# One tile of 64 columns in place of two tiles of 32 in a sequential recurrence

## The edit

The two calls for 32 outputs each become one call for 64, in the recurrence's product and in the fill, and the idle matmuls use 64 columns of the array. The number of streamed columns in each call stays as it was: 16 for a product, 40 for a fill part, 512 or 256 for an idle matmul.

```diff
@@ fill_input
-            for c in range(2):
-                last = pe.matmul(acc[c * 32:(c + 1) * 32, t0:t0 + FILL_T, h * HB:(h + 1) * HB], wsc[h][:, c * 32:(c + 1) * 32],
-                                 stage[j][:, t0:t0 + FILL_T, :], start=(part == 0), stop=True, skip_group_check=True)
-            return last
+            return pe.matmul(acc[:, t0:t0 + FILL_T, h * HB:(h + 1) * HB], wsc[h], stage[j][:, t0:t0 + FILL_T, :],
+                             start=(part == 0), stop=True, skip_group_check=True)
 
         def keep_clock(pe, n):
-            pe.matmul(PS[2][0:32, 0:n], idle[:, 0:32], idle[:, 0:n], start=True, stop=True)
+            pe.matmul(PS[2][0:64, 0:n], idle[:, 0:64], idle[:, 0:n], start=True, stop=True)
@@ the recurrence
-                        for c in range(2):
-                            last = pe.matmul(PS[s][c * 32:(c + 1) * 32, t * B:(t + 1) * B], vt[:, c * 32:(c + 1) * 32],
-                                             prev, start=False, stop=True, skip_group_check=True)
-                        last.then_inc(step_mm, 1)
+                        pe.matmul(PS[s][0:64, t * B:(t + 1) * B], vt[:, :], prev, start=False, stop=True, skip_group_check=True
+                                  ).then_inc(step_mm, 1)
```

## The computation

```python
def _L1_ffn_ref(x, W, V, gamma, beta):
    Wx = jnp.einsum('bti,hi->bth', x, W)
    ...
    Wx = ((flat - mean) * jax.lax.rsqrt(var + BN_EPS) * gamma + beta).reshape(B, T, H)
    Vt = V.T
    def step(yt, wx_t):
        yt = jax.nn.sigmoid(wx_t + yt @ Vt)
        return (yt, yt)
    y0 = jnp.zeros((B, H), dtype=Wx.dtype)
    _, ys = jax.lax.scan(step, y0, jnp.swapaxes(Wx, 0, 1))
    return jnp.swapaxes(ys, 0, 1)
```

## Where the time went without the edit

| what | value |
|---|---|
| time, median of 3 runs | 4900.96 us (4898.95 to 4902.76) |
| the profiled execution's own time, and its span | 4903.5 us, 4901.7 us |
| first and last product of the recurrence start | 3008.7 us, 4895.1 us |
| TensorE busy, share of the span | 95% |
| granted clock, 3200 to 4901 us | 1.00 |
| granted clock, 1620 to 1641.2 us | 0.50 |
| one pass of the recurrence's product alone, median | 183 ns |
| sigmoids of the recurrence, mean | 3,600 of 178 ns |

### Its profile

One profiled execution on the slowest core, in us unless ns is written; L12 is line 12 of the kernel. 1 busy time (PEld: TensorE's weight loads), 2 busy tenths in 40 slices (PEclk: granted clock), 3 DMA queues, 4 the chain that ended last, 5 costly groups with the idle time before them and its releaser, 6 DMA issues.

```text
span 4901.7 us, 109523 instructions
## 1 busy us (share of the span) xinstructions
PE 4640.4 (95%) x41393; PEld 2872.9 (59%) x41393; DVE 1582.5 (32%) x3154; ACT 1713.4 (35%) x5943; POOL 106.8 (2%) x195
## 2 busy tenths in 40 slices
PE   8899999997777998999999899999999999999999
PEld 2499999973333536999999533333333333333333
DVE  5755533333433377555333463000000000000000
ACT  3201234454544130023444682333333333333333
POOL 1000000000000000000000000000000000000000
PEclk9899999997888798999999998999999999999999
DMA  3100000011213251000000350000000000000000
GB/s 81 50 0 0 0 0 0 0 29 49 59 50 92 78 136 30 0 0 0 0 0 0 81 139 21 16 16 16 16 16 16 16 16 16 16 16 16 16 16 12
DMA packets 154768, 138.81 MB, mean 28 GB/s; under 512 B 87614, under 2 KB 154206, under 8 KB 154718
## 3 DMA queue, kind: packets, MB, share of 16 engines
q1 hardware_dynamic: 154718, 138.24, 11.6%
HBM read 79.18 MB, written 58.98 MB: 28 GB/s over the span
## 4 chain that ended last, share of the span: by engine, by line
PE 89%; DVE 4%; issue 3%; ACT 3%; SPq 0%; ACTq 0%; DVEq 0%; POOL 0%; DMA 0%; POOLq 0%; PEldq 0%
PE ps L667 20%; PE ps L586 19%; PE ps L564 16%; PE ps L746 15%; PE ps L547 3%; PE ps L525 3%; PE ps L662 3%; PE ps L537 3%; ACT sums L844 2%; PE ps L605 1%; DVE img L986 1%; PE ps L654 1%; PE ps L628 1%; PE ps L644 1%; PE ps L618 1%
## 5 line engine op out<-in xcount | busy, mean ns | idle before, releaser
L667 PE MATMUL ps<-idle 128*32 128x512 bf16 (+1 forms) x5760 | 1599.2, 338 | 0.0
L746 PEld LDWEIGHTS ps<-xl,vt 65*32 65x32 f32 x14400 | 521.0, 108 | 1163.0 <-ACT xl L938 1111.0
L938 ACT ACTIVATE xl<-ps 64x16 f32<-64x16 f32 x3600 | 639.8, 178 | 1249.2 <-PE ps L746 1249.2
L586 PE MATMUL ps<-xl,taps 128*128 128x128 f32 (+2 forms) x7880 | 913.9, 279 | 4.7 <-DVE xl L1123 4.7
L586 PEld LDWEIGHTS ps<-xl,taps 128*128 128x128 f32 x7880 | 913.6, 191 | 5.3 <-issue 5.3
L746 PE MATMUL ps<-xl,vt 65*32 65x16 f32 x14400 | 871.3, 193 | 7.8
L564 PE MATMUL ps<-split 128*128 128x400 f32 x4140 | 779.8, 351 | 13.5 <-DVE split L1118 13.5
L564 PEld LDWEIGHTS ps<-split 128*128 128x128 f32 x4140 | 777.8, 189 | 15.9 <-issue 14.6
L1198 DVE TENSOR_TENSOR xl<-xl 64x480 f32<-64x480 f32 x120 | 116.3, 969 | 1774.0 <-PEq L743 887.8
L816 ACT ACTIVATE img<-xl 128x144 f32 x788 | 366.3, 465 | 548.5 <-DVE xl L1100 548.5
L1100 DVE SCALAR_TENSOR_TENSOR xl<-ps,img 128x144 f32<-128x144 f32 x788 | 323.8, 411 | 589.1 <-PE ps L586 589.1
(11 more groups left out here) (135 smaller groups left out, 2352.7 us busy)
## 6 DMA issues: line engine op xcount, KB each, us to landing
ring<-in_x_dram SPq DMA_DIRECT2D x288, 100.0 KB, 2.4
x_dram<-sums SPq DMA_DIRECT2D x288, 100.0 KB, 2.2
t_dram<-sums SPq DMA_DIRECT2D x144, 100.0 KB, 2.2
ring<-t_dram SPq DMA_DIRECT2D x144, 100.0 KB, 2.4
ring<-x_dram SPq DMA_DIRECT2D x144, 100.0 KB, 2.4
xl<-x_dram SPq DMA_DIRECT2D x30, 480.0 KB, 6.3
out_dram<-xl SPq DMA_DIRECT2D x30, 480.0 KB, 4.7
img<-in_L_ffn_weight_dram SPq DMA_DIRECT2D x4, 512.0 KB
```

The source lines that it names most:

```text
L586: last = pe.matmul(acc[:, :, lo:hi], taps[:, (k * NO + d + 2) * 128:(k * NO + d + 3) * 128], column[h][:, :, lo + d:hi + d], start=(n == 0 ...
L667: pe.matmul(PS[2][0:32, 0:n], idle[:, 0:32], idle[:, 0:n], start=True, stop=True)
L746: last = pe.matmul(PS[s][c * 32:(c + 1) * 32, t * B:(t + 1) * B], vt[:, c * 32:(c + 1) * 32], prev, start=False, stop=True, skip_group_che ...
L938: act.activation(yb[0:64, s % 2, :, t], PS[s % 2][0:64, t * B:(t + 1) * B], ACT.Sigmoid).then_inc(step_y, 1)
```

## Measured

The edit cost 2.6% of the run time.

The changed kernel takes 5,035.05 us (median of 4 runs, 5,027.97 to 5,041.16) against 4,901.86 us (4 runs): 133 us more, a ratio of 1.0263 with a 95% interval of 1.0233 to 1.0292.

What follows compares the result with a forecast made beforehand. A chain through two engines, not TensorE's throughput, bounds the recurrence. First pass 0.18 to 0.21 plus 0.03 plus 0.055 us against 0.24 gave +0.045 us for 3,600 steps, +162 us, 5,063; predicted 5,060 us, range 4,855 to 5,120.

Steps and rivals of the forecast that it cites:

- Overlap of the two tiles: In the recurrence's product, the small 0.02 us spacing of passes suggests that the two 32-column tiles overlap.
- Width of the loads: In the recurrence's product, a 64-column load has a mean of 139 ns against 108, so the first pass comes 0.03 us later.
- The sum: Last product's end in a recurrence step: 0.265 to 0.295 us against 0.24, taken as +0.045 us a step, +162 us.
- the later first pass: In each recurrence step, the first pass comes some 0.03 us later because its load brings 64 columns.
- the full 0.055 us of spacing between two passes of 64 columns: In one 64-column tile the second pass waits for its own load, about 0.055 us at the full clock.
- The passes that fall away: In each recurrence step, two passes fewer at about 0.02 us of spacing each would save 0.04 us.
- The way to the other side: Second pass's load hidden, old 0.02 us spacing: step 0.01 us shorter, about 4,865 us; faster by over 0.2% given 0.23.
- Fills and idle matmuls off the path: They run in the rest of each recurrence step, release nothing in it and were expected to stay off the path.

## Review

### Why the kernel became slower, as predicted, but by less

**The main cause.** Each of the 3,600 steps waits for its product, and with the change its two weight loads of 64 columns stand one behind the other, where before two tiles of 32 columns loaded and multiplied mostly side by side. Against a product of one call of 32 columns, which leaves half of the outputs without the state's part, two loads of 64 cost 54 ns a step (the recurrence took 2,020.0 us against 1,825.6), the second tile of 32 only 17 ns (1,886.4 us). The difference, 37 ns for 3,600 steps, is the 133 us that the kernel lost.

**Overlap of the two tiles: right.** The prediction took the close spacing of the four passes for a sign that the two tiles overlap. With both calls of 32 sent through the same 32 columns of the array, with as many loads of the same width, the kernel took 5,073.63 us in place of 4,906.65: the same two passes cost 63 ns a step there and 17 ns in a tile of their own. The Trainium skill, TensorEngine Tiling (Array Packing), Key Properties, says that different tiles can execute weight loads and matmuls in parallel. Here the trace agrees in the main: 46 of 63 ns are hidden. The loads show it most plainly: from the first one's start to the last one's end it takes 0.14 us for four loads in two tiles, 0.14 for two loads alone, and 0.20 for four in one tile. Where the 17 ns that are not hidden arise, no run here shows.

**Width of the loads: right.** The prediction priced a load of 64 columns some 0.03 us over one of 32. With one call of 48 columns in the tile of 64 the recurrence took 1,922.7 us, half way between one call of 32 and one of 64. Both halves are 27 ns a step for 2 x 16 columns, 0.84 ns a column. With one call of 32 the product, the fills and the idle matmuls all used tiles of 32 columns, in the other two kernels all used tiles of 64; so one straight line through the three also says that the tile's size and the wider idle matmuls add nothing that shows. The records of the loads carry it too: their median is 107, 122 and 136 ns for 32, 48 and 64 columns, and the second load of a step ends 0.14, 0.16 and 0.19 us after the start of the first. The Trainium skill, TensorE: Matmul & The Clock Gate, section LDWEIGHTS (loading the stationary operand), gives the load's time as its columns over 1.2 in ns, which is 0.83 a column. This fp32 product agrees in the growth by column, at a granted clock of 1.00; for the whole load of 64 columns that rule gives 53 ns, an estimate from the page, and the record has 136.

**The sum: the sign right, two terms mis-sized.** Forecast were 45 ns a step and 162 us; 37 ns and 133 us were measured. Its own bounds, 0.265 to 0.295 us against 0.24, are 25 to 55 ns.
- The prediction put 0.03 us for the later first pass and then the full 0.055 us of spacing between two passes of 64 columns on the loss, 85 ns in all. But in a tile of 32 the second pass also waits for its own load, of about 27 ns, and that had to be taken off: the measured term is 54 ns, 27 for each of two loads.
- The passes that fall away were to give back 0.02 us each, 0.04 in all. That spacing was a mean over three gaps, and one of them is the second pass in the same tile, which stays. It was also counted from 0.18 us, the median of all passes, where the first pass of a step takes 0.20 in the kernel with one call of 32. Taking the second tile's call away gave 17 ns.
The two errors, 31 ns too much and 23 too much given back, point in opposite directions, so their sum came out 8 ns off: the closeness of the total is luck in part. The spacing came from the recorded ends of matmuls, which are modelled; the start of the sigmoid behind them, 0.29 us after the first load before and 0.33 after, is the firmer reading.

**The way to the other side: did not happen.** A second pass hidden behind the first, at the old spacing, would have made the kernel faster, about 4,865 us. In one tile the second load started 0.05 us after the first (two loads of 136 ns each take 0.19 us in the timeline).

**Fills and idle matmuls off the path: right.** The next product's load starts 0.23 us after the sigmoid's start before and after the change, although the idle matmuls use twice as many columns of the array. With them unchanged and only the product's loads narrowed to 48 columns, 97 us of the loss came back.

### What to carry to other kernels

In a chain where every step waits for one small matmul, count the weight columns that stand one behind another up to the last pass, not the instructions: splitting the outputs over two column tiles halves that number, and costs less than it saves (17 against 54 ns here). Price such a change against what stays: a second pass in the same tile waits for its load before and after. Change the tile size of all that runs between such matmuls together, or the engine waits at the change (0.48 us in place of 0.05 here).

### What was not expected of the hardware

Mixing tile sizes cost far more than either size. With the product at 64 columns and the fills and idle matmuls at 32 the kernel took 6,823 to 6,834 us in three of four executions, with the product at 32 and the rest at 64 it took 6,655.74 us. In the profiles of both, the granted clock of the recurrence was 0.50, the lower level, to its end, while the same idle matmuls went with 1.00 where all tiles had one size. The clock did not fall in the recurrence: it stood at 0.50 at the first product in every profiled kernel. In the kernels before and after the change it then rose to 1.00 within 3 and 12 us, out of steps of 0.67 and 0.81 us in which the product's load came 0.05 us after the sigmoid's end. In the mixed kernels, with steps of 1.01 to 1.08 us in which that load came 0.41 to 0.50 us after it, the clock never rose. So at the lower clock a step with a fill took 1.02 us with the product at 32 and the rest at 64, against 0.67 with all tiles at 32 and 0.81 with all at 64: the rest is the waiting. The clock by itself costs 0.67 against 0.52 with all tiles at 32. In the one execution of the first that had a mean clock of 0.959 the kernel took 5,341 us, 306 more than with 64 columns throughout. Why the clock rose in that one and not in the others, no trace here shows.
